# Edge attention: 4 of 16 source tiles multiplied in fp32 instead of as two bf16 halves

## What was changed

Four tiles in 16 (1, 5, 9 and 13, called exact) are no longer split. VectorE writes their product to SBUF in fp32 as it does for the tiles that GpSimd handles, ScalarE makes no cast and GpSimd no lower half, and TensorE multiplies the fp32 product (the stationary operand) by fp32 values: four matmuls of 65 columns a tile instead of eight bf16 ones. The fp32 values of the four tiles are summed once in each block from their two bf16 parts by GpSimd, into a buffer that starts with a column of ones and lies in the space of another stage's rows. GpSimd then makes 10 lower halves a block instead of 14, ScalarE 10 casts instead of 14.

```diff
-    on_pool = [u for u in range(T) if u not in on_vector]
+    exact = [u for u in range(T) if u % 4 == 1]
+    on_pool = [u for u in range(T) if u not in on_vector and u not in exact]
+    whole = k.rows[:, :, :].rearrange("p a d -> p (a d)")[:, 0:2 * len(exact) * (DH + 1)].rearrange(
+        "p (b s d) -> p b s d", b=2, s=len(exact))
...
     def wait_low(eng, g, n):
+        if n % T in exact:
+            eng.wait_ge(k.aux.sem, g * (2 * T) + k.aux.count(RING + n + 1))
+            return
...
             pool.sem_inc(k.aux2.sem, 8)
+            pool.memset(whole[:, :, :, DH:DH + 1], 1.0).then_inc(k.squared.sem, 1)
             with pool.Fori(0, pairs) as g:
                 for b in range(2):
+                    pool.wait_ge(k.ring[b].sem, g * 128 + k.ring[b].count(16 + 128))
+                    pool.tensor_tensor(whole[:, b, :, 0:DH], vals[:, b, 1::4, 0:DH], vals[:, b, 1::4, DH:2 * DH],
+                                       ALU.add).then_inc(k.squared.sem, 1)
...
                         wait_low(pe, g, b * T + u)
+                        if u == exact[0]:
+                            pe.wait_ge(k.squared.sem, g * 2 + k.squared.count(2 + b))
+                        if u in exact:
+                            for t in range(4):
+                                last_one = pe.matmul(acc[b][:, t, DH:VALUE_COLS], product[u % 8][:, t * P:(t + 1) * P],
+                                                     whole[:, b, exact.index(u), :], start=False, stop=False,
+                                                     skip_group_check=True)
+                            last_one.then_inc(k.astep.sem, 1)
+                            continue
...
-                    if n % T in on_vector:
+                    if n % T not in on_pool:
                         continue
...
                         if u in on_pool:
                             wait_product_read(dve, g, b * T + u)
+                        elif u in exact:
+
+                            dve.wait_ge(k.astep.sem, g * (2 * T) + k.astep.count(2 * T + b * T + u - 7))
                         bank = k.bank[u % RING]
-                        dve.scalar_tensor_tensor(product[u % 8] if u in on_pool else bank, bank, 1e30, at[:, u, :],
+                        dve.scalar_tensor_tensor(bank if u in on_vector else product[u % 8], bank, 1e30, at[:, u, :],
                                                  ALU.min, ALU.mult).then_inc(k.aux.sem, 1)
```

More of the change, by code:

```diff
@@ L2891, in edge_attention_stage @@
          upper=2 * pairs * len(on_vector), hi=2 * pairs * len(on_pool), astep=n + 2 * T, stat=2 * pairs + 2,
-         step=8 * pairs, loaded=4)
+         step=8 * pairs, loaded=4, squared=2 * pairs + 1)
     for b in range(2):
```

## The program it belongs to

```python
for l in range(2):
    q = ((x @ Wq[l].T + bq[l]) * scaling).reshape(n, H, DH)
    k = (x @ Wk[l].T).reshape(n, H, DH)
    v = (x @ Wv[l].T).reshape(n, H, DH)
    scores = jnp.einsum('ehd,ehd->eh', q[tgt], k[srcidx])
    m = jax.ops.segment_max(scores, tgt, num_segments=n)
    p = jnp.exp(scores - m[tgt])
    s = jax.ops.segment_sum(p, tgt, num_segments=n)
    w = p / (s[tgt] + 1e-16)
    agg = jax.ops.segment_sum(w[:, :, None] * v[srcidx], tgt, num_segments=n)
```

## The kernel as it stood

| what | value |
|---|---|
| median of 3 runs | 6870.6 us (6864.56 to 6870.6) |
| profiled execution | 6880.31 us, span 6878.5 us |
| TensorE matmul busy | 5325.8 us (77%) |
| VectorE busy | 4112.3 us (60%) |
| ScalarE busy | 2062.9 us (30%) |
| GpSimd busy | 2022.1 us (29%) |
| exponentials of edge attention (L2806) | 1024, from 2473.5 to 4263.6 us, in two stretches |
| lower halves by GpSimd (L2709) | 896, 582.0 + 432.9 us busy |

### One profiled run, no edit

How to read it: one execution, slowest core, us unless ns; L and a number is a source line. 1 busy time by engine, 2 the same in 40 slices (tenths; PEclk the granted TensorE clock), 3 DMA queues, 4 the chain that set the end, 5 groups by cost and what they waited for, 6 DMA issues and landing times. The chain is left out here.

```text
span 6878.5 us, 112846 instructions
## 1 busy us (share of the span) xinstructions
PE 5325.8 (77%) x31743; PEld 2664.0 (39%) x32297; DVE 4112.3 (60%) x6558; ACT 2062.9 (30%) x3632; POOL 2022.1 (29%) x1588
## 2 busy tenths in 40 slices
PE   8978498977886768885686888476878876857898
PEld 3444143443342234442223444133334764423333
DVE  7854711245335978874497887765453666364565
ACT  1142111032120059962003997111322342210211
POOL 0012112100023359952334997200313420220110
PEclk9978699988998989998898999778979998878999
DMA  1030111011115134411512442013011001111000
GB/s 36 0 145 31 49 55 37 30 70 60 43 61 112 43 75 104 109 46 49 125 41 63 100 109 67 9 37 115 23 61 45 0 0 54 50 50 55 32 21 34
DMA packets 414980, 386.46 MB, mean 56 GB/s; under 512 B 247568, under 2 KB 312785, under 8 KB 414849
## 3 DMA queue, kind: packets, MB, share of 16 engines
q1 hardware_dynamic: 410240, 368.11, 18.5%
q10 hardware_dynamic: 4608, 16.78, 1.1%
HBM read 296.54 MB, written 79.89 MB: 55 GB/s over the span
## 5 line engine op out<-in xcount | busy, mean ns | idle before, releaser
L279 PE MATMUL banks<-weights,store 128*128 128x512 bf16 (+3 forms) x6962 | 1427.4, 359 | 223.0 <-PEq L333 65.4
L279 PE MATMUL banks<-store 128*128 128x512 bf16 (+3 forms) x5260 | 1044.1, 346 | 310.1 <-DVE moments L2579 111.5
L472 POOL TENSOR_TENSOR store<-tmp,store 128x512 f32 (+1 forms) x412 | 465.8, 1134 | 2504.8 <-ACT store L448 1739.4
L279 PE MATMUL banks<-store,weights 128*128 x4268 | 995.7, 391 | 183.3 <-PEq L2905 78.8
L279 PEld LDWEIGHTS banks<-weights,store 128*128 (+1 forms) x7080 | 692.7, 102 | 942.0 <-issue 327.7
L279 PEld LDWEIGHTS banks<-store 128*128 128x128 bf16 (+2 forms) x5344 | 442.7, 99 | 886.7 <-DVE moments L2579 239.4
L2806 ACT ACTIVATE banks<-banks 128x512 f32<-128x512 f32 x1024 | 596.3, 582 | 485.7 <-PE banks L2771 484.8
L279 PEld LDWEIGHTS banks<-store,weights 128*128 128x128 bf16 x4368 | 437.2, 100 | 742.0 <-issue 249.6
L2579 DVE CUSTOM_DVE_ANT_0 store<-banks,store 128x2048 bf16<-128x2048 f32 x256 | 575.0, 2289 | 104.5 <-PE banks L279 90.2
L2709 POOL TENSOR_TENSOR store<-store 128x512 bf16<-128x512 f32 x512 | 582.0, 1157 | 89.3 <-ACT store L2817 86.9
L2787 PE MATMUL banks<-store 128*128 128x129 bf16 x4096 | 501.5, 222 | 92.8 <-POOL store L2709 79.9
(11 more groups left out here) (358 smaller groups left out, 6472.5 us busy)
## 6 DMA issues: line engine op xcount, KB each, us to landing
store<-k_dram SPq DMA_DIRECT2D x192, 256.0 KB
store<-at_dram SPq DMA_DIRECT2D x80, 512.0 KB, 4.9
store<-xn_dram SPq DMA_DIRECT2D x9, 4096.0 KB
xn_dram<-tmp SPq DMA_DIRECT2D x128, 256.0 KB, 2.0
store<-v_dram SPq DMA_DIRECT2D x64, 512.0 KB
store<-a_dram SPq DMA_DIRECT2D x48, 512.0 KB, 4.7
store<-k_dram ACTq DMA_DIRECT2D x32, 512.0 KB, 19.7
store<-q_dram SPq DMA_DIRECT2D x192, 64.0 KB
```

The costliest lines, as they stand in the source:

```text
L279: last = pe.matmul(out, stationary, moving, start=start and n == 0, stop=stop and n == len(pairs) - 1, skip_group_check=True)
L472: pool.tensor_tensor(lo, shaped(k.tmp[0:rows_out, j, 0:cols_out]), hi, ALU.subtract).then_inc(k.lo.sem, 1)
```

## On the chip

The edit saved 0.75% of the run time.

The change takes the median from 6867.58 to 6817.36 us, 50.2 us less; the ratio is 0.9925 with a 95% interval of 0.9908 to 0.9943. The whole interval lies under 1, so the kernel is faster, by less than 1%. The time is inside the forecast range, but the gain is less than half of the 112 us from the measured 6867.58 us to the forecast 6756 us. The profiled span goes from 6878.5 to 6818.6 us.

The account below looks back on a forecast made before the run. The prediction took TensorE, at 14.6 us a block, as the longest engine after the change, and 15.3 us a block for the coupled engines: 1.8 us x 64 = 115 us less, at 6756 us, range 6700 to 6830.

Parts of the forecast that it names:

- GpSimd set the pace before: Edge attention before the change: GpSimd paces eight tiles at 8.55 us, a block of 16 at 17.1 us.
- would fall to 11.9 us: GpSimd's work a block after the change: 10 lower halves of 1.13 us plus one sum of about 0.6 us.
- ScalarE would fall to 13.6 us: ScalarE's work a block in edge attention, from 15.7 us, with 4 of 30 instructions taken away.
- VectorE stay at 14.15: VectorE's busy time a block in edge attention, 14.15 us, kept unchanged.
- GpSimd's gap of 0.65 us: Gap among GpSimd's lower halves in eight tiles, said to come from the vector tiles' hold on a bank and to stay.
- TensorE would rise to 14.6 us: TensorE's work a block, up 2.0 us from 12.6: an exact tile's products take 0.85 us instead of about 0.36.
- A block would take 15.3 us: Edge attention block of 16 tiles after the change: four coupled engines miss the 14.6 us floor, saving 1.8 us a block.
- GpSimd's sum was costed as 0.6 us: New sum of values on GpSimd, once a block: half a lower half's elements, about 0.6 us.
- The strongest way to slower: TensorE's fp32 weight load and columns don't overlap, about 0.45 us a matmul, 18.4 us a block, about 6950 us; slower: chance 0.08.

## Afterwards

### Why the forecast had the direction right and the gain more than twice too large

**The main cause.** Neither before nor after the change does the busiest engine set the pace alone. A chain of work through one score bank does, the bank of a tile that VectorE splits (a vector tile, 3 or 11 of 16). VectorE's lower half frees the bank, TensorE makes new scores into it, ScalarE goes through its instructions up to the exponentials of the next vector tile and the tile behind it, VectorE makes these tiles' products, the vector tile's cast and its lower half. Here it is in the kernel before:

```profile
2650.66 0.58 ACT L2806 ACTIVATE banks<-banks 128x512 f32<-128x512 f32 x1 [0.69 <-PE banks L2771]
...
2655.79 0.58 ACT L2806 ACTIVATE banks<-banks 128x512 f32<-128x512 f32 x1
...
2656.49 0.69 DVE L2861 SCALAR_TENSOR_TENSOR store<-banks,store 128x512 f32<-128x512 f32 x1 [0.42 <-ACT banks L2806]
2657.10 0.68 DVE L2868 CAST store<-banks 128x512 bf16<-128x512 f32 x1
2657.82 0.69 DVE L2871 TENSOR_TENSOR store<-banks,store 128x512 bf16<-128x512 f32 x1
...
2658.56 0.39 PE L2770 MATMUL banks<-store 128*128 128x512 bf16 x1 [0.52 <-DVE store L2871]
...
2659.21 0.58 ACT L2806 ACTIVATE banks<-banks 128x512 f32<-128x512 f32 x1 [0.69 <-PE banks L2771]
```

ScalarE works without a stop from 2650.66 to 2655.79 (5.13 us, five exponentials and five casts), and the other steps are 0.70, 0.61, 0.72, 0.74 and 0.65 us: 8.55 us for eight tiles, 17.1 us a block of 16. In the kernel after, two of the five casts belong to exact tiles and are gone, ScalarE's part takes 3.86 us (2665.96 to 2669.82; one exponential starts 0.78 us behind the last, after a wait for its scores), and the chain closes in 7.82 us, 15.65 us a block; TensorE's own work would allow 14.56. To that comes the new sum of the fp32 values, which GpSimd makes at the start of a block ahead of a lower half that TensorE waits for: in that half of the block eight tiles take 8.33 us, together 16.15 us a block.

The runs show both parts. With the sum moved into the block before, eight tiles took 7.82 to 7.83 us throughout, and the program 6789.18 us instead of 6817.36. With half of the columns left out of GpSimd's lower halves, and the sum where the change has it, eight tiles took the same 7.82 to 7.83 us (6783.34 us). With half of the columns of VectorE's cast and lower half left out too, which are steps of the chain, they took 7.29 to 7.30 us, TensorE's own time, and the program 6716.67 us. So of the 1.6 us a block above TensorE's work the sum's place makes 0.5, and the chain 1.1 once GpSimd's lower halves are short.

**GpSimd set the pace before, and would fall to 11.9 us; ScalarE would fall to 13.6 us, VectorE stay at 14.15.** The busy times were right: measured 11.7, 13.6 and 14.1 us a block from the busy times in 500 us (363.50, 422.18 and 435.68), and the new sum took 0.67 us where 0.6 was estimated. That GpSimd set the pace is not what the trace shows. The chain above closes in the same 8.55 us without GpSimd in it, and GpSimd's gap of 0.65 us ends with a cast of ScalarE that stands right behind the first exponential of that chain. This is read from the trace; no run changed one engine alone in the kernel before.

**TensorE would rise to 14.6 us.** The number is right, the road to it wasn't. An exact tile's fp32 products took 0.84 us against 0.85 forecast. But the price came from four records of a two-column fp32 matmul, 0.85 us together, where the granted clock was 0.50 (0.55 over the 8 us of the timeline that the forecast read), the lower of TensorE's two levels (1.2 and 2.4 GHz); at a granted clock of 1.00 the same four take 0.37 us. And one fp32 matmul of the program stands in the trace as two records: the four matmuls of an exact tile are eight records. A price about twice too high was applied to half as many records. The timeline of the kernel before at the higher level:

```profile
5443.88 0.50 PE L1855 MATMUL banks<-kv,tmp 128*128 128x2 f32 x4
5444.25 1.52 PE L279 MATMUL banks<-weights,store 128*128 128x266 bf16 x12
```

**A block would take 15.3 us, 0.7 us above the busiest engine.** This step failed: what a block takes above TensorE's 14.56 us is 1.6 us, not 0.7. The 0.7 was a guess with one argument, that the old gap of 0.65 us at a vector tile stays. The trace lists next to no wait of TensorE for that bank any more (0.2 us in 350), since the 0.84 us of an exact tile now stand ahead of those scores. As a chain it stayed and was worth more, 1.1 us a block, and the sum's place, put at nothing in the path, made the other 0.5. The chain could have been added up from the timeline of the kernel before: 8.55 us less two casts of 0.51 us is 7.5 us, an estimate that is already above TensorE's 7.28 us for eight tiles. Cheaper matmuls hardly shorten it: with the exact tiles' matmuls made cheap, at 0.12 us instead of 0.84, and the sum left at the start of the block, eight tiles took 7.78 us (6782.45 us). In the half of the block without the sum that is the chain; in the other half a late lower half of GpSimd made ScalarE's exponentials late.

**GpSimd's sum was costed as 0.6 us of an engine with room.** The engine had room, with waits of 90.4 us in 350; the place had none. The sum stood ahead of the lower half of tile 0, for which TensorE waits, and cost 0.5 us a block, 28 us of the program's time (6817.36 against 6789.18 us).

**The strongest way to slower, an fp32 weight load that its columns don't hide behind (about 6950 us).** It didn't happen: the four matmuls of an exact tile, eight records of 65 columns, took 0.84 us, 0.21 us a matmul and not 0.45. The Trainium skill, page "TensorE: Matmul & The Clock Gate", section "Weight-path perf modes — Fast Weight Load (FWL) and DoubleRow", says that the fast weight load is not used for FP32 weights. By that, the trace agrees: a load record of 128 fp32 columns has 192 ns, one of 128 bf16 columns 97 ns.

**Two explanations that fell.** That runs of three lower halves in a row make TensorE wait: with the exact and the vector tiles spread so that no three follow each other the program took 6824.29 us, no gain, and TensorE waited for the vector tile's bank again, 16.5 us of 350 on the matmuls. Why that wait came back was argued from the order of the tiles and not tested. That a cast waits too long behind an exponential in ScalarE's order: with the exponentials one tile ahead instead of two it took 6890.30 us, slower than before the change, and TensorE's waits for the vector tile's bank rose from 0.2 to 42.2 us in 350.

**What stays open.** With GpSimd whole, the sum moved and VectorE's two operations shortened, eight tiles took 7.68 to 7.70 us, 15.4 us a block and not 14.6 (6770.44 us). So there is a second limit just under the chain. TensorE waited there for GpSimd's lower halves of 1.16 us and for nothing else of weight, so they are the likely cause; its own loop wasn't followed.

### What to carry to other kernels

When several engines are coupled through a few buffers and come within 10% of each other, the sum of busy times no longer gives the pace. An engine that is busy 15.8 of 17.1 us doesn't set the pace if its gap ends with another engine's work. Follow one buffer round all engines until it comes back to the same point, add up that chain before and after the change, and compare it with the new busiest engine: here 15.65 us against 14.56. And a small piece of work on an engine with room costs its full length if it stands ahead of what the critical engine waits for; put it behind an event that the engine waits for anyway.

When a price is read from another stage, read that stage's granted clock, and count how many records one instruction of the program leaves.

### What the runs showed of the hardware

One fp32 matmul with a 128 by 128 stationary operand and 65 columns leaves two records and takes 0.21 us at a granted clock of 0.99 (eight records in 0.84 us). With 2 columns at 1.00 it takes 0.18 us (two matmuls, four records, in 0.37): 63 columns more add 0.03 us. The four bf16 pairs (129 and 65 columns) that it replaces take 0.35 us a tile, against 0.84 us for fp32. On GpSimd half the columns don't take half the time: 670 ns for 256 against 1158 for 512.
